# An eight-core graph-network kernel: rank comparisons kept apart, narrower slots, x products over 64 rows, transfers behind the first, new orders

**Trace summary.** One profiled execution on the slowest core, in us unless ns is written; L12 is line 12 of the kernel. 1 busy time (PEld: TensorE's weight loads), 2 busy tenths in 40 slices (PEclk: granted clock), 3 DMA queues, 4 the chain that ended last, 5 costly groups with the idle time before them and its releaser, 6 DMA issues.

```text
span 97.5 us, 1977 instructions; the slowest of 8 cores (93.4 to 97.5 us)
## 1 busy us (share of the span) xinstructions
PE 84.7 (87%) x595; PEld 58.3 (60%) x598; DVE 74.2 (76%) x345; ACT 48.6 (50%) x171; POOL 24.2 (25%) x74
## 2 busy tenths in 40 slices
PE   5948599999999989998998999867999989999920
PEld 2307496856487864473467996423578764578820
DVE  5616628997988899998989999896099999901460
ACT  1402056499999165999395544452501222016850
POOL 5607778807878750000000000000000000000000
PEclk9998555599999999999999999999999999999999
DMA  0989600000000000000000000000000000000003
GB/s 0 141 191 349 175 4 0 3 7 3 0 0 0 0 3 0 7 0 3 0 0 0 7 0 0 0 0 0 0 10 0 0 0 0 0 0 7 3 12 109
DMA packets 2164, 2.53 MB, mean 26 GB/s; under 512 B 643, under 2 KB 1670, under 8 KB 2150
## 3 DMA queue, kind: packets, MB, share of 16 engines
q1 hardware_dynamic: 1856, 2.05, 7.9%
q10 hardware_dynamic: 294, 0.32, 2.0%
HBM read 2.10 MB, written 0.26 MB: 24 GB/s over the span
## 4 chain that ended last, share of the span: by engine, by line
PE 44%; DVE 28%; ACT 9%; DMA 6%; issue 5%; POOL 3%; DVEq 1%; ACTq 0%; POOLq 0%
PE ring L500 10%; PE rest L500 8%; PE ring L503 7%; DVE hot L1581 7%; DVE slot L1581 7%; DMA biases_less<-biases_dram 6%; PE pna L503 5%; PE pna L500 5%; DVE slot L1485 4%; PE adj L503 4%; ACT slot L1014 3%; PE adj L500 2%; PE rest L503 2%; DVE hot L1592 2%; ACT sq L1038 2%
## 5 line engine op out<-in xcount | busy, mean ns | idle before, releaser
L500 PE MATMUL ring<-hot,parts 128*128 128x328 bf16 (+1 forms) x46 | 10.6, 339 | 0.1
L1485 DVE TENSOR_TENSOR slot<-slot 128x32 f32<-128x32 f32 (+5 forms) x36 | 9.5, 312 | 0.9 <-ACT slot L1014 0.5
L503 PE MATMUL ring<-all_zero 128*128 128x512 bf16 x21 | 8.4, 540 | 1.0 <-DVE all_zero L1355 1.0
L1014 ACT ACTIVATE slot<-ring 128x512 f32<-128x512 f32 (+1 forms) x16 | 8.1, 525 | 1.3 <-PE ring L500 1.2
L1581 DVE TENSOR_TENSOR hot<-slot 128x32 f32<-128x32 f32 (+5 forms) x34 | 8.1, 273 | 0.4 <-ACT slot L1084 0.4
L1581 DVE TENSOR_TENSOR slot<-slot 128x32 f32<-128x32 f32 (+5 forms) x34 | 8.4, 276 | 0.0
L503 PE MATMUL pna<-constb 128*128 128x512 bf16 x32 | 7.7, 379 | 0.0
L1084 ACT ACTIVATE slot<-ring 128x384 f32<-128x384 f32 (+1 forms) x8 | 4.0, 503 | 5.5 <-PE ring L500 5.4
L500 PEld LDWEIGHTS ring<-hot,parts 128*128 128x128 bf16 x48 | 4.7, 98 | 2.7
L1544 DVE RECIPROCAL st<-st 128x4 f32<-128x4 f32 (+1 forms) x10 | 1.7, 169 | 5.7 <-ACT st L1123 5.7
L1078 ACT ACTIVATE x2T<-rest 128x128 f32<-128x128 f32 (+1 forms) x3 | 0.8, 311 | 10.0 <-PE rest L500 10.0
(11 more groups left out here) (272 smaller groups left out, 233.1 us busy)
## 6 DMA issues: line engine op xcount, KB each, us to landing
adjT<-adj_cols_dram SPq DMA_DIRECT2D x2, 256.0 KB, 6.5
weights<-w_rest_dram SPq DMA_DIRECT2D x1, 480.5 KB, 7.9
xT<-x_t_dram SPq DMA_DIRECT2D x2, 128.0 KB, 6.7
constb<-consts_b_dram ACTq DMA_DIRECT2D x1, 176.5 KB, 6.5
rowsel<-sel_rows_dram SPq DMA_DIRECT2D x1, 169.0 KB, 8.0
table<-tables_dram SPq DMA_DIRECT2D x1, 160.0 KB, 7.7
wpre<-w_pre_dram ACTq DMA_DIRECT2D x1, 128.0 KB, 6.6
constf<-consts_f_dram SPq DMA_DIRECT2D x1, 128.0 KB, 6.6
```

What stands on the lines that cost most here:

```text
L500: return nc.tensor.matmul(*a, start=False, stop=True, skip_group_check=True, **k)
L503: return nc.tensor.matmul(*a, start=True, stop=True, skip_group_check=True, **k)
L1014: A(slot0[t.b][:, graph_of(k), lo:hi], ring[fill_at["g0", t.n, 2 * k + j][0]][:, 0:hi - lo], ACT.Copy).then_inc(s["slot0"], 1)
L1485: mark((what, t.n, h), V.tensor_tensor(dst, dst, src, ALU.max))
```

**Old kernel.**

| what | value |
|---|---|
| time, median of three | 99.01 us |
| profiled execution, its own time | 99.18 us |
| its span, slowest core (all eight: 93.4 to 97.5) | 97.5 us |
| PE busy | 84.7 us (87%) |
| DVE busy | 74.2 us (76%) |
| ACT busy | 48.6 us (50%) |
| POOL busy | 24.2 us (25%) |
| chain that ended last | PE 44%, DVE 28%, ACT 9%, DMA 6%, issue 5% |

**Reference program.**

```
# L0: h[n,m] = x[n] @ Wa + x[m] @ Wb + b;  over the neighbours m of n: mean, max, min, std
# m_all = [m, m * amp(deg), m * att(deg)];  L0 = concat(x, m_all) @ W_post + b_post
x = layernorm(x + L0(x, adj))
x = layernorm(x + adj @ (x @ W) + bias)                      # L1
# L2: rows with more than 10 neighbours drop the neighbours whose (rank+1) % skip == 0 (and the mirror);
#     per feature: sort the neighbours' values, 0.25/0.5/0.75 quantiles weighed 0.25/0.5/0.25
#     out = x + agg;  L2 = relu(out @ W1 + b1) @ W2 + b2, times mask
x = layernorm(x + L2(x, adj, mask))
x = layernorm(x + (adj + I) @ x / rowsum(adj + I))           # L3
```

**Patch.**

- Slots 4 to 12 are narrower: 92, 64, 44, 28, 16, 16, 8, 8, 8 columns instead of 96, 72, 48, 32, 16, 16, 16, 16, 16; the sum W0 goes from 840 to 796. The fold of slots 8 and 9 with 10 and 11 is cut to the width of the latter.
- The two comparisons of `dr` write two matrices (k = 0, 1) instead of being added on VectorE, and TensorE takes both off in `va`.
- The row of column numbers is held in bf16, and `P` is four comparisons with a scalar instead of one with a broadcast operand.
- `bdx`, a block matrix padded with zeros, becomes `wx`; the x products of layer 0 run over 64 rows each, those of the two halves side by side, as a step `yx` of their own.
- The transfers behind the first three of SyncE's queue are issued once the first adjacency has landed; `wpre` moves into that queue.
- `f3` (the epsilon row) moves from VectorE to GpSimd, and all orders are new.

```diff
-CAP0 = (128, 128, 128, 128, 96, 72, 48, 32, 16, 16, 16, 16, 16)
-CAP2 = (128, 128, 128, 128, 96, 72, 48, 32, 16, 16, 16)
+CAP0 = (128, 128, 128, 128, 92, 64, 44, 28, 16, 16, 8, 8, 8)
+CAP2 = CAP0[:-2]
...
-IDENT, PLACE, THR = 0, 128, 256
+IDENT, THR = 0, 128
 MISC = THR + (K0 + 1) * G
 NOT_MEMBER, EPS_COL, STEP_COL, CAP_COL, ONE_COL, LN_COL = range(MISC, MISC + 6)
 CF = MISC + 6
 IDENTB, NEGID, UMX, AFTER, AHEAD, ONESB = (128 * k for k in range(6))
 COLSEL = ONESB + 1
-CB = COLSEL + 2 * 32 + 1
+PLACE = COLSEL + 2 * 32 + 1
+CB = PLACE + 128
...
 TENSOR_ORDER = """
-    wu:0@0 wu:1@0 wu:2@0 wu:3@0 wu:4@0 wu:5@0 wu:6@0 wu:7@0 wu:8@0 wu:9@0 wu:10@0 wu:11@0 rk@0 kc@0 dg@0 lv@0
-    wu:12@0 qp@0 dg@1 so1@0 q1@0 kc@1 rk@1 wu:13@0 wu:14@0 lv@1 q2@0 qp@1 ss@0 va@0 q1@1 g0:0-0@0 rk2@0 g0:0-1@0
-    g0:1-0@0 so2@0 q2@1 g0:1-1@0 so1@1 g0:2-0@0 g0:2-1@0 cr@0 g0:3-0@0 g0:3-1@0 ptr@0 wp@0 mt@0 ss@1 ymx:0@0 ya:0@0
-    yb:0@0 ymx:1@0 ya:1@0 yb:1@0 g0:0-0@1 g0:0-1@1 g0:1-0@1 g0:1-1@1 va@1 b1@0 rk2@1 g0:2-0@1 b2x@0 b2@0 so2@1
-    g0:2-1@1 g0:3-0@1 g0:3-1@1 g2:0@0 cr@1 g2:1@0 ptr@1 mt@1 ymx:0@1 ya:0@1 yb:0@1 ymx:1@1 ya:1@1 yb:1@1 yc:0@1
-    wr:0@0 kw:0@0 yc:1@1 kw:1@0 kw:2@0 kw:3@0 kw:4@0 b1@1 b2x@1 wr:1@0 ck@1 b2@1 kw:0@1 kw:1@1 g2:0@1 g2:1@1 wr:2@0
-    b3@0 ax:0@0 b3@1 wr:0@1 ax:1@0 ax:2@0 c4x@0 c2@0 c4x:0@1 kw:2@1 c3@0 wr:1@1 c4x:1@1 c4@0"""
+    wu:0@0 wu:1@0 wu:2@0 wu:3@0 wu:4@0 wu:5@0 wu:6@0 wu:7@0 wu:8@0 wu:9@0 wu:10@0 wu:11@0 wu:12@0 dg@0 kc@0 rk@0
+    wu:13@0 wu:14@0 lv@0 wu:15@0 wu:16@0 wu:17@0 qp@0 dg@1 rk@1 kc@1 q1@0 so1@0 lv@1 q2@0 qp@1 ss@0 va@0 g0:0-0@0
+    g0:0-1@0 rk2@0 g0:1-0@0 g0:1-1@0 q1@1 so1@1 so2@0 g0:2-0@0 q2@1 g0:2-1@0 cr@0 g0:3-0@0 g0:3-1@0 va@1 ptr@0 wp@0
+    mt@0 ss@1 ymx:0@0 yx@0 rk2@1 ya:0@0 ymx:1@0 yb:0@0 g0:0-0@1 g0:0-1@1 ya:1@0 yb:1@0 g0:1-0@1 g0:1-1@1 mt@1
+    g0:2-0@1 so2@1 g0:2-1@1 b1@0 g0:3-0@1 b2x@0 b2@0 yx@1 cr@1 ya:0@1 ptr@1 g0:3-1@1 g2:0@0 g2:1@0 ymx:0@1 ya:1@1
+    ymx:1@1 yb:0@1 yb:1@1 yc:0@1 yc:1@1 kw:0@0 kw:1@0 kw:2@0 kw:3@0 b1@1 b2x@1 ck@1 b2@1 g2:0@1 g2:1@1 wr:0@0 kw:0@1
+    wr:1@0 wr:2@0 c4x@0"""
 TENSOR_LAST = """
-    kw:3@1 kw:4@1 kw:5@1 kw:6@1 kw:7@1 kw:8@1 kw:9@1 kw:10@1 wr:2@1 ax:0@1 ax:1@1 ax:2@1 wu:15@0 wu:16@0 c2:0@1
-    c2:1@1 wu:17@0 c3:0@1 c3:1@1 c4:0@1 c4:1@1 c6@0 wu:18@0 wu:19@0 wu:20@0 c6:0@1 c6:1@1"""
+    kw:1@1 kw:2@1 kw:3@1 wr:0@1 b3@0 ax:0@0 ax:1@0 b3@1 ax:2@0 kw:4@1 c2@0 wr:1@1 kw:5@1 c3@0 kw:6@1 c4@0 c4x:0@1
+    c4x:1@1 kw:7@1 ax:0@1 wr:2@1 ax:1@1 ax:2@1 wu:18@0 wu:19@0 c2:0@1 c2:1@1 wu:20@0 c3:0@1 c3:1@1 c4:0@1 c4:1@1
+    c6@0 wu:21@0 wu:22@0 wu:23@0 wu:24@0 c6:0@1 c6:1@1"""
...
 VECTOR_ORDER = """
-    bz@0 nb@0 gt@0 bs@0 cd@0 ol@0 ne@0 la@0 fl@0 pl@0 nb@1 P@0 f1@0 gt@1 cd@1 h0:0-2@0 dr@0 em@0 ng@0 h0:2-13@0 ol@1
-    la@1 ws@0 fl@1 pl@1 P@1 we@0 s2@0 tr:0-0-4@0 h2:0-2@0 tr:0-4-7@0 h2:2-3@0 tr:0-7-10@0 f2@0 f3@0 h2:3-4@0
-    tr:1-0-4@0 em@1 tr:1-4-10@0 h0:0-8@1 ad:0-4@0 h0:8-10@1 za:0@0 ng@1 h0:10-12@1 ne@1 h0:12-13@1 za:1@0 zb:0@0
-    zb:1@0 dr@1 nx:0@0 h2:4-6@0 tr:0-0-4@1 h2:6-8@0 tr:0-4-7@1 we@1 h2:8-10@0 tr:0-7-10@1 ad:0-4@1 nx:1@0 r1@0 r2@0
-    h2:10-11@0 h2:0-4@1 s2@1 tr:1-0-7@1 h2:4-6@1 tr:1-7-10@1 so:0-54@0 nx:0@1 so:54-66@0 wg:0@0 wg:1@0 nx:1@1 r1@1
-    r2@1 h2:6-10@1 ck@1 h2:10-11@1 wg:2@0 so:0-62@1 wg:0@1 so:62-66@1 wg:1@1 wg:2@1"""
+    bz@0 nb@0 gt@0 cd@0 bs@0 ol@0 la@0 fl@0 pl@0 nb@1 P@0 ne@0 f1@0 gt@1 cd@1 em@0 dr@0 ol@1 h0:0-2@0 ng@0 h0:2-13@0
+    la@1 pl@1 f2@0 P@1 fl@1 ne@1 ws@0 s2@0 we@0 dr@1 tr:0-0-7@0 h2:0-3@0 tr:0-7-10@0 h0:0-4@1 tr:1-0-7@0 em@1
+    tr:1-7-10@0 h0:4-6@1 h2:3-4@0 h0:6-10@1 ng@1 h0:10-12@1 h2:4-6@0 h0:12-13@1 ad:0-4@0 we@1 za:0@0 za:1@0 zb:0@0
+    zb:1@0 tr:0-0-4@1 nx:0@0 h2:6-8@0 tr:0-4-10@1 s2@1 h2:8-10@0 nx:1@0 r1@0 r2@0 ad:0-4@1 h2:10-11@0 h2:0-2@1
+    tr:1-0-4@1 h2:2-4@1 tr:1-4-10@1 so:0-6@0 h2:4-6@1 so:6-30@0 nx:0@1 h2:6-8@1 so:30-42@0 h2:8-10@1 so:42-48@0
+    nx:1@1 ck@1 r1@1 h2:10-11@1 r2@1 so:48-66@0 wg:0@0 so:0-12@1 wg:1@0 so:12-18@1 wg:2@0 so:18-62@1 wg:0@1
+    so:62-66@1 wg:1@1 wg:2@1"""
...
 GPSIMD_ORDER = """
-    cs@0 pd@0 bi:0@0 sk@0 bi:1@0 wc@0 odd@0 sk@1"""
+    cs@0 pd@0 bi:0@0 sk@0 bi:1@0 sk@1 wc@0 odd@0 f3@0"""
...
-        bdx = sb("bdx", [128, 2, 3 * D])
+        wx = sb("wx", [128, 3 * D])
...
-        drop = each("drop", [128, G, N], BF16)
+        drop = each("drop", [128, 2, G, N], BF16)
...
             sp.dma_start(adjT[0][:, :, :], adj_cols[:, 0:G, :]).then_inc(adj_in[0], 16)
             sp.dma_start(constf[:, THR:CF], consts_f[:, THR:CF]).then_inc(thr_in, 16)
+            sp.dma_start(mask8[:, :], node_mask).then_inc(mask_in, 16)
+            sp.wait_ge(adj_in[0], 16)
             sp.dma_start(xT[0][:, :, :], x_t[:, 0:PAIRS, :]).then_inc(x_in[0], 16)
+            sp.dma_start(wpre[:, :], w_pre).then_inc(w_pre_in, 16)
+            sp.dma_start(adjT[1][:, :, :], adj_cols[:, G:2 * G, :]).then_inc(adj_in[1], 16)
             sp.dma_start(constf[:, 0:THR], consts_f[:, 0:THR]).then_inc(consts_in, 16)
-            sp.dma_start(adjT[1][:, :, :], adj_cols[:, G:2 * G, :]).then_inc(adj_in[1], 16)
-            sp.dma_start(mask8[:, :], node_mask).then_inc(mask_in, 16)
             sp.dma_start(xT[1][:, :, :], x_t[:, PAIRS:2 * PAIRS, :]).then_inc(x_in[1], 16)
             sp.dma_start(weights[:, :], w_rest).then_inc(w_rest_in, 16)
             sp.dma_start(rowsel[0:64, :], sel_rows).then_inc(rowsel_in, 16)
             sp.dma_start(table[0:32, :, :, :].rearrange("p k a d -> p (k a d)"), tables).then_inc(table_in, 16)
             sp.dma_start(own_loop[:, :], adj_diag).then_inc(loops_in, 16)
...
                 pe.wait_ge(s["drop"], given(t))
-                add(PA[t.b][:, :], negid, flat(drop[t.b][:, :, :]))
-                for g in range(G):
-                    last = add(cols(PA[t.b], g), drop[t.b][:, g, :], negid)
+                for k in range(2):
+                    add(PA[t.b][:, :], negid, flat(drop[t.b][:, k, :, :]))
+                    for g in range(G):
+                        last = add(cols(PA[t.b], g), drop[t.b][:, k, g, :], negid)
                 last.then_inc(s["va_ps"], 1)
...
-            def ya(t, h):
+            def yx(t):
                 pe.wait_ge(s["mTs"], given(t))
-                pe.wait_ge(bias_ok, 2)
                 pe.wait_ge(wok, 2)
                 if t.fast:
                     pe.wait_ge(s["rank"], given(t))
                 else:
                     pe.wait_ge(s["mx"], given(t, 2))
                 for c in range(PAIRS):
...
-                    (add if c else new)(cols(half(t, h), c, 3 * D), xT[t.b][:, c, :], bdx[:, h, :])
+                    for h in range(2):
+                        own = slice(64 * h, 64 * h + 64)
+                        (add if c else new)(cols(half(t, h), c, 3 * D), xT[t.b][own, c, :], wx[own, :])
+
+            def ya(t, h):
+
+                pe.wait_ge(s["mTs"], given(t))
+                pe.wait_ge(bias_ok, 2)
                 for c in range(PAIRS):
                     add(half(t, h)[:, c * 3 * D:c * 3 * D + D], ones_row[:, :], bias_part[:, 1, :])
...
             def bx(t):
                 act.wait_ge(prod_ps, 1)
-                act.wait_ge(padded, 2)
-                for h in range(2):
-                    at = slice(64 * h, 64 * h + 64)
-                    last = A(bdx[at, h, :], PZ[0][at, 0:3 * D], ACT.Copy)
-                last.then_inc(wok, 1)
+                A(wx[:, :], PZ[0][:, 0:3 * D], ACT.Copy).then_inc(wok, 1)
...
-            act.dma_start(wpre[:, :], w_pre).then_inc(w_pre_in, 16)
...
-                own(V.memset(bdx[:, :, :], 0.0))
...
             def P_(t):
                 need(("placed", t.n))
-                dve.wait_ge(consts_in, 16)
-                V.tensor_tensor(Pb[t.b][:, :, :], to_graphs(place), per_row(placed[t.b][:, :], N),
-                                ALU.is_equal).then_inc(s["P"], 1)
+                dve.wait_ge(constb_in, 16)
+                for g in range(G):
+                    last = V.tensor_scalar(Pb[t.b][:, g, :], place, placed[t.b][:, g:g + 1], None, ALU.is_equal)
+                last.then_inc(s["P"], 1)
...
-            def f3(t):
-
-                dve.wait_ge(den_ok, 1)
-                own(V.tensor_tensor(rows[:, EPSD, :], den[:, :], den[:, :], ALU.mult))
-                V.tensor_scalar(rows[:, EPSD, :], rows[:, EPSD, :], D * LN_EPS, None, ALU.mult).then_inc(eps_ok, 1)
...
-                one, other = (lambda g: skp[t.b][:, 0, g:g + 1]), (lambda g: skp[t.b][:, 1, g:g + 1])
-                for g in range(G):
-                    mark(("drop", t.n, g), V.tensor_scalar(drop[t.b][:, g, :], near[t.b][:, g, :], one(g), None, ALU.is_equal))
-                for g in range(G):
-                    need(("drop", t.n, g))
-                    last = V.scalar_tensor_tensor(out=drop[t.b][:, g, :], in0=near[t.b][:, g, :], scalar=other(g),
-                                                  in1=drop[t.b][:, g, :], op0=ALU.is_equal, op1=ALU.add)
+                for k in range(2):
+                    for g in range(G):
```

(43 more changed lines are left out.)

**Predicted.** The prediction took VectorE to bound the kernel up to the last sort. From 99.0 us it took 3.0 (VectorE work), 2.0 (idle gap) and 0.5 (start), and gave back 0.8 for new waits and extra work: 94.3 us, range 92.3 to 97.3.

**After the run.** Run time went up by 0.99%.

The changed kernel takes 99.64 us (median of 20 runs, 98.70 to 100.93) against 98.99 us for the kernel before (20 runs, 97.58 to 100.58). The ratio is 1.0099, with a 95% interval of 1.0063 to 1.0134: about 1% slower, where 94.3 us was forecast.

A forecast was written before the change was run, and what follows sets the result against it.

The forecast's parts named there:

- VectorE bounds the kernel up to the last sort: Up to the last sort VectorE sets the time; 3.0 us less work there was booked as 3.0 us gained.
- 18 sort steps and the weighings kept for behind x2: Turn 0 work kept behind turn 1's x2 fills VectorE's 3.1 us wait for slot fills; 2.0 us gained.
- The start: VectorE's 2.7 us wait for the first adjacency shrinks as other transfers are held behind it; 0.5 us net gained.
- Two plain comparisons at 240 ns: In the dilation comparison, they replace passes of 295 + 360 ns on VectorE, saving 1.4 us in all.
- The halved x products relieve TensorE: Nearly full TensorE gets relief around x2 from halved x products, while extra drop terms cost some; no separate size given.
- The tail stays: The tail of some 13 us behind the sort is left much as it is by the change.
- The way to the other side: Late transfers shift TensorE, which sets turn 1's x2; saved VectorE work becomes waiting: 99.8 us. Slower by over 1%: 0.04.

**Why the prediction was wrong.**

The main cause of the slowdown is a fall of TensorE's clock that the new order brings on. It takes out four idle matmuls ahead of the slot fills of turn 1. TensorE then waits 2.0 us for x2 (the input of these fills), and on all eight cores the granted clock falls below full (0.52 through the fills of the slowest core, the 1.2 GHz level). There the fills take 6.0 us instead of the 3.9 of full clock, and VectorE, which has used up the work that was kept for it, waits 1.3 to 2.6 us. With eight idle matmuls put into that wait, and nothing else changed, the clock stays at 1.00, VectorE's wait is 0.3 us and the kernel takes 97.35 us instead of 99.64. In the kernel before, where such falls hit three of eight cores, none of them among the four that ended last, six more idle matmuls moved the median by 0.3 us and the ratio by 0.8%. The Trainium skill, page "TensorE: Matmul & The Clock Gate", section "HAM oscillation — how this bites in real kernels", tells of the same pattern: TensorE waits between groups of matmuls, the gate closes, and the next group starts cold. Its remedy is an order of work that keeps TensorE warm; idle matmuls in the wait serve the same end, and here they gave 2.3 us.

This is worth more than the whole slowdown, and less than half of the 5.3 us between forecast and measurement. The second cause is the held transfers. With the transfers of before put back alone, x2 of turn 1 comes 55.0 us behind the first link (VectorE's first work on an adjacency) instead of 57.3, and the ratio to the kernel before falls from 1.0099 to 0.9960, with intervals apart. That too is as much as the slowdown (0.3 us by the medians, 1.4% by the ratios). The two repairs were not run together, so they can't be added up.

Point by point:

- *VectorE bounds the kernel up to the last sort, so 3.0 us less work there is 3.0 us of time.* The work did shrink, by 2.7 us (74.2 to 71.5 us busy), so the size was near. The step that failed first is "VectorE bounds". Between the first link and x2 of turn 1, core 5 of the changed kernel has 6.9 us less VectorE work than before and takes the same 57.0 us, with TensorE busy for 51.8 of them. The new order puts more work of turn 1 ahead of turn 0's first norm (its x1 comes 36.2 us after the first link instead of 31.5), and VectorE's savings became waits: on core 5 for the row selectors 2.3 us (before none) and for results of ScalarE 1.5, 1.6 and 1.4 us. The first of these is the held transfers, which the forecast booked as a gain. With the orders of before around the same new operations and transfers the mean span of the cores is 93.3 us against 95.1 over all runs. So the new operations are worth 1.8 us to a core when the order lets them be; the slowest core showed 1.0 us of it, and the time was 97.88 us.
- *18 sort steps and the weighings kept for behind x2 fill 2.0 of 3.1 idle us.* This step missed outright. It is right that they fill idle time; but work moved behind x2 only helps if x2 comes earlier by as much, and x2 did not come earlier. VectorE had 20.6 us of work behind x2 instead of 16.9, more than the 20.1 us that the whole stretch took before. Even without the fall of the clock the stretch is 21.0 us. And 1.3 to 2.6 us of waiting stayed, since the next thing after the 18 steps is a weighing whose weights TensorE makes only behind the slow fills.
- *The start gives 0.5 us.* This missed with its sign. The first link started at 5.8 us instead of 7.7 at the latest, 1.0 us sooner on the mean, but the second adjacency and the row selectors came later: P of turn 0 (the placement matrix) ended 6.0 us behind the first link instead of 4.8, and VectorE stood still for the selectors on every core, 1.7 us on the mean and 3.5 at most. With the transfers of before the changed kernel took 99.33 us, 0.3 less by the medians and 1.4% less by the ratios; the mean span of the cores fell from 96.5 to 95.2 us. So the hold cost something between 0.3 and 1.4 us where 0.5 was booked as a gain.
- *Two plain comparisons at 240 ns.* They took 349 ns on the slowest core, where the sixteen cost 4.4 us against 4.2 for the old pair of passes, and 270 on another. The forecast had also reckoned with the means of single operations (295 + 360 ns, 5.2 us for eight pairs), though consecutive ones overlap and the pairs kept VectorE busy for 4.2 us only. Going back to the old comparison cost 0.6 us by the medians and 0.2% by the ratios, which is not certain, instead of the 1.4 us booked.
- *The halved x products relieve TensorE.* True as a mechanism: the products over 64 rows start within 10 ns of each other in pairs, and the eight records of turn 0 take 0.9 us (30.6 to 31.5 us, core 1) where the eight of before took 0.9 and 0.8 us, half by half. The Trainium skill, same page, section "Part 3: Packing small matmuls — row/col tiling", has it that matmuls in different row groups run at the same time, and the trace agrees. It was not enough to bring x2 forward.
- *The tail stays.* Right: 11.7 us on core 5 against 11.8.
- The way to the other side that the forecast named, x2 set by TensorE with VectorE's savings turned into waiting, is in good part what happened. Its trigger, transfers held behind the first, is shown for x2: putting them back brings it forward by 2.3 us. But it has TensorE alone as what sets x2, where five matmuls a turn less did not bring it forward, and it said nothing of the clock. So that its 99.8 us meets the 99.64 measured is partly luck. The side it stands for, slower by over 1%, had been given a chance of 0.04.

What stays open: the late row selectors are one thing that holds x2 of turn 1 back; which dependence of the new order holds it besides was read from the chain of waits and not isolated. The order with only the selectors' step moved back was not run. With the fall of the clock prevented in both, old and new orders take 97.10 and 97.35 us, and four runs each don't tell these apart, though the mean span of the cores is 1.8 us shorter in the old ones (93.0 against 94.8).

**What to carry to other kernels.**

Before booking savings on the busiest engine, ask whether the next hand-over (here x2 of turn 1) would come sooner: where the chain to it changes engines, the savings become waits, and work put off until behind it lengthens the end. When an order is rewritten, count what the matrix engine does in each wait ahead of its heavy groups; matmuls without a result may be holding its clock. Here the order left out about a microsecond of them, and putting in 1.9 us gave 2.3 us back. When transfers are held back to let the first one land sooner, look for the step that needs each of them, and whether the new order has moved that step forward. With eight cores look at the slowest and at the mean apart: here a set of changes gained 1.8 us on the mean and 1.0 us on the slowest. And compare more than one execution: the profiled one of the kernel before had a mean span 0.7 us above that of its nineteen runs on another occasion.

**What the runs showed of the hardware.**

- A TensorE wait of 2.0 us ahead of the fills was followed by half clock on every core. A wait of 0.9 us, behind 0.4 us more, was followed by it on three of eight cores running the same program, and one of 0.3 us on none of eight.
- Adding eight idle matmuls (1.9 us in their row) made TensorE's busy time on the slowest core fall, from 84.9 to 83.9 us; the fills behind them ran at full clock.
- The same 128x128 bf16 comparison took 261 ns on the mean on one core and 349 ns on another in one execution. What differs between them was not settled.
- The held transfers made the first link even over the cores: it started between 4.4 and 5.8 us, before between 4.5 and 7.7. They also landed the row selectors late enough that VectorE waited for them on all eight cores, up to 3.5 us.
